# Banks, order and engine split of the last batch in a decoder layer with local cross attention

## What was changed

It acts on the last batch alone (`b == B - 1`), and on the order of the tail from where batch 30 nears the end of its cross attention. The steps of batch 31 get banks of their own from a table. KV and KXT of batch 31 move ahead of the end of batch 30's cross attention. The steps G, U, HT, D of batch 30 are woven anew between the SX, TX and output steps of batch 31, and the fill steps are counted anew. VectorE takes from GpSimd the rotation sum of the queries, the rounding shift before XQ and that of the second half of the hidden values; it takes from ScalarE the odd TX copies and both scalings of the norms, which read mean and reciprocal directly, so GpSimd no longer computes their bias. The rows of x2 and y3 of batch 31 lie in `px`, which is free by then.

```diff
@@ -60,6 +60,12 @@
              NO=7, PO=7, XQ=7, HT=7, D=7)
 SCORES = (0, 1)
 XSCORES = (5, 6)
+
+LAST_BANKS = {("KV", 0): 0, ("KV", 1): 1, ("KXT",): 0, ("NX",): 4, ("QX",): 2, ("QXT",): 4, ("OX", 0): 2, ("OX", 1): 2, ("BX", 0): 0, ("BX", 1): 1,
+              ("NO",): 2, ("PO",): 4, ("HT", 0): 7, ("HT", 1): 4, ("D", 0): 2, ("D", 1): 3}
+LAST_BANKS.update({("TX", s, e): 3 + e for s in range(4) for e in range(2)})
+LAST_BANKS.update({(kind, n): (5, 6, 0, 1)[2 * (n % 2) + (kind == "U")] for kind in "GU" for n in range(4)})
+LAST_XSCORES = (0, 1)
...
@@ -256,14 +262,17 @@
...
         (31, 'T', 12), (29, 'D', 0), (30, 'TX', 2, 1), (29, 'HT', 1), (30, 'TX', 3, 0), (29, 'D', 1), (30, 'TX', 3, 1),
-        (30, 'OX', 1), (31, 'T', 13), (30, 'BX', 0), (31, 'T', 14), (30, 'BX', 1), (31, 'T', 15), (30, 'NO'),
-        (31, 'O', 3), (30, 'PO'), (31, 'fill', 0, 6), (31, 'KV', 0), (31, 'fill', 0, 10), (31, 'KV', 1), (31, 'W', 1), (30, 'XQ'), (31, 'fill', 0, 4), (31, 'NX'), (30, 'G', 0),
-        (30, 'U', 0), (31, 'QX'), (30, 'G', 1), (30, 'U', 1), (31, 'fill', 0, 8), (31, 'KXT'), (31, 'fill', 0, 8), (31, 'QXT'), (30, 'fill', 0, 4), (30, 'G', 2), (30, 'U', 2),
-        (30, 'G', 3), (30, 'U', 3), (31, 'fill', 0, 11), (31, 'SX', 0), (31, 'fill', 0, 14), (31, 'SX', 1), (31, 'fill', 0, 4), (31, 'TX', 0, 0), (31, 'TX', 0, 1), (30, 'HT', 0),
-        (31, 'SX', 2), (31, 'fill', 0, 4), (31, 'TX', 1, 0), (31, 'TX', 1, 1), (31, 'SX', 3), (31, 'OX', 0), (31, 'TX', 2, 0), (30, 'D', 0),
-        (31, 'TX', 2, 1), (30, 'HT', 1), (31, 'TX', 3, 0), (30, 'D', 1), (31, 'fill', 0, 6), (31, 'TX', 3, 1), (31, 'fill', 0, 3), (31, 'OX', 1), (31, 'fill', 0, 4), (31, 'BX', 0),
-        (31, 'fill', 0, 4), (31, 'BX', 1), (31, 'fill', 0, 5), (31, 'NO'), (31, 'fill', 0, 9), (31, 'PO'), (31, 'fill', 0, 64), (31, 'XQ'), (31, 'fill', 0, 2), (31, 'G', 0), (31, 'U', 0), (31, 'fill', 0, 8), (31, 'G', 1), (31, 'U', 1),
-        (31, 'fill', 0, 8), (31, 'G', 2), (31, 'U', 2), (31, 'fill', 0, 12), (31, 'G', 3), (31, 'U', 3), (31, 'fill', 0, 16), (31, 'HT', 0), (31, 'fill', 0, 9), (31, 'D', 0), (31, 'fill', 0, 8), (31, 'HT', 1), (31, 'fill', 0, 8), (31, 'D', 1),
+        (30, 'OX', 1), (31, 'KV', 0), (31, 'T', 13), (30, 'BX', 0), (31, 'T', 14), (31, 'KV', 1), (30, 'BX', 1),
+        (31, 'T', 15), (30, 'NO'), (31, 'O', 3), (30, 'PO'), (31, 'KXT'), (31, 'W', 1), (31, 'fill', 3, 5), (30, 'XQ'),
+        (31, 'NX'), (31, 'fill', 3, 6), (30, 'G', 0), (30, 'U', 0), (31, 'QX'), (30, 'G', 1), (31, 'fill', 3, 12),
+        (31, 'QXT'), (30, 'U', 1), (31, 'fill', 3, 3), (31, 'SX', 0), (31, 'fill', 2, 12), (31, 'SX', 1), (31, 'TX', 0, 0),
+        (31, 'TX', 0, 1), (30, 'G', 2), (30, 'U', 2), (31, 'SX', 2), (31, 'TX', 1, 0), (31, 'TX', 1, 1), (30, 'G', 3),
+        (30, 'U', 3), (31, 'SX', 3), (31, 'OX', 0), (31, 'TX', 2, 0), (31, 'TX', 2, 1), (31, 'fill', 7, 4), (31, 'TX', 3, 0),
+        (31, 'TX', 3, 1), (31, 'OX', 1), (30, 'HT', 0), (31, 'BX', 0), (31, 'BX', 1), (31, 'fill', 5, 4), (31, 'NO'),
+        (30, 'D', 0), (30, 'HT', 1), (31, 'PO'), (30, 'D', 1), (31, 'fill', 5, 42), (31, 'XQ'), (31, 'fill', 3, 2),
+        (31, 'G', 0), (31, 'U', 0), (31, 'G', 1), (31, 'U', 1), (31, 'fill', 3, 8), (31, 'G', 2), (31, 'U', 2),
+        (31, 'fill', 3, 8), (31, 'G', 3), (31, 'U', 3), (31, 'fill', 3, 16), (31, 'HT', 0), (31, 'fill', 3, 8), (31, 'D', 0),
+        (31, 'fill', 3, 8), (31, 'HT', 1), (31, 'fill', 5, 4), (31, 'D', 1),
     ],
     "dve": [
         (29, 'SX', 3), (30, 'CS'), (28, 'D', 0), (30, 'R', 15), (31, 'kT'), (28, 'HT', 1), (31, 'S', 0), (30, 'mask'),
...
         (31, 'R', 9), (29, 'HS', 0), (29, 'U', 2), (31, 'S', 5), (30, 'QXT'), (29, 'U', 3), (31, 'O', 1), (31, 'S', 6),
-        (31, 'R', 10), (31, 'R', 11), (31, 'R', 12), (30, 'SX', 0), (31, 'W', 0), (29, 'HS', 1), (30, 'SX', 1),
-        (31, 'S', 7), (29, 'HC', 0), (30, 'SX', 2), (29, 'HT', 0), (29, 'HC', 1), (31, 'R', 13), (31, 'R', 14),
-        (31, 'R', 15), (30, 'SX', 3), (31, 'CS'), (29, 'D', 0), (29, 'HT', 1), (29, 'D', 1), (29, 'ZS'), (31, 'mask'),
-        (31, 'O', 2), (30, 'BX', 0), (30, 'BX', 1), (30, 'OS'), (30, 'NO'), (31, 'O', 3), (30, 'PO'), (30, 'FS'),
-        (31, 'KV', 0), (30, 'QN'), (31, 'KV', 1), (30, 'QC'), (31, 'W', 1), (30, 'XQ'), (31, 'YS'), (31, 'NX'),
-        (30, 'U', 0), (31, 'QX'), (30, 'U', 1), (31, 'KXT'), (30, 'HS', 0), (30, 'U', 2), (31, 'QXT'), (30, 'U', 3),
-        (30, 'HS', 1), (31, 'SX', 0), (30, 'HC', 0), (31, 'SX', 1), (30, 'HT', 0), (30, 'HC', 1), (31, 'SX', 2),
-        (31, 'SX', 3), (30, 'D', 0), (30, 'HT', 1), (30, 'D', 1), (30, 'ZS'), (31, 'BX', 0), (31, 'BX', 1), (31, 'OS'),
-        (31, 'NO'), (31, 'PO'), (31, 'FS'), (31, 'QN'), (31, 'QC'), (31, 'XQ'), (31, 'U', 0), (31, 'U', 1), (31, 'HS', 0),
-        (31, 'U', 2), (31, 'U', 3), (31, 'HC', 0), (31, 'HS', 1), (31, 'HT', 0), (31, 'HC', 1), (31, 'D', 0),
-        (31, 'HT', 1), (31, 'D', 1), (31, 'ZS'),
+        (31, 'R', 10), (31, 'R', 11), (31, 'R', 12), (30, 'SX', 0), (31, 'W', 0), (29, 'HS', 1), (30, 'SX', 1), (31, 'S', 7),
+        (29, 'HC', 0), (30, 'SX', 2), (29, 'HT', 0), (29, 'HC', 1), (31, 'R', 13), (31, 'R', 14), (31, 'R', 15),
+        (30, 'SX', 3), (31, 'CS'), (29, 'D', 0), (29, 'HT', 1), (29, 'D', 1), (29, 'ZS'), (31, 'mask'), (31, 'O', 2),
+        (31, 'KV', 0), (30, 'BX', 0), (30, 'BX', 1), (31, 'KV', 1), (30, 'OS'), (30, 'NO'), (31, 'O', 3), (30, 'PO'),
+        (30, 'FS'), (31, 'KXT'), (30, 'QN'), (30, 'QC'), (31, 'W', 1), (31, 'YS'), (30, 'XQ'), (31, 'NX'), (30, 'U', 0),
+        (31, 'QX'), (31, 'QXT'), (30, 'U', 1), (31, 'SX', 0), (30, 'HS', 0), (31, 'SX', 1), (31, 'TX', 0, 1), (30, 'U', 2),
+        (31, 'SX', 2), (31, 'TX', 1, 1), (30, 'U', 3), (31, 'SX', 3), (31, 'TX', 2, 1), (30, 'HC', 0), (30, 'HS', 1),
+        (31, 'TX', 3, 1), (30, 'HT', 0), (31, 'BX', 0), (31, 'BX', 1), (31, 'OS'), (30, 'HC', 1), (31, 'NO'), (30, 'D', 0),
+        (30, 'HT', 1), (31, 'PO'), (31, 'FS'), (30, 'D', 1), (30, 'ZS'), (31, 'X2'), (31, 'QN'), (31, 'QC'), (31, 'XQ'),
+        (31, 'U', 0), (31, 'U', 1), (31, 'HS', 0), (31, 'U', 2), (31, 'U', 3), (31, 'HC', 0), (31, 'HS', 1), (31, 'HT', 0),
+        (31, 'HC', 1), (31, 'D', 0), (31, 'HT', 1), (31, 'D', 1), (31, 'ZS'), (31, 'out'),
     ],
     "act": [
         (29, 'TX', 1, 1), (29, 'SX', 2), (29, 'OX', 0), (29, 'TX', 2, 0), (30, 'T', 13), (31, 'kT'), (29, 'TX', 2, 1),
         (29, 'SX', 3), (29, 'TX', 3, 0), (30, 'T', 14), (31, 'qT', 1), (29, 'TX', 3, 1), (31, 'S', 0), (29, 'OX', 1),
-        (30, 'T', 15), (31, 'S', 1), (31, 'Q', 0, 2), (30, 'O', 3), (31, 'T', 0), (28, 'out'), (29, 'NO'),
-        (31, 'Q', 1, 2), (31, 'T', 1), (31, 'S', 2), (29, 'X2'), (31, 'qT', 2), (31, 'V'), (31, 'T', 2), (31, 'T', 3),
-        (31, 'S', 3), (31, 'O', 0), (31, 'T', 4), (30, 'NX'), (29, 'G', 0), (31, 'T', 5), (31, 'S', 4), (29, 'G', 1),
-        (31, 'qT', 3), (31, 'T', 6), (31, 'C'), (29, 'G', 2), (31, 'T', 7), (31, 'O', 1), (31, 'T', 8), (29, 'G', 3),
-        (31, 'S', 5), (31, 'T', 9), (31, 'S', 6), (30, 'SX', 0), (30, 'TX', 0, 0), (31, 'T', 10), (30, 'TX', 0, 1),
-        (30, 'SX', 1), (31, 'T', 11), (30, 'TX', 1, 0), (31, 'S', 7), (30, 'TX', 1, 1), (30, 'SX', 2), (30, 'OX', 0),
-        (30, 'TX', 2, 0), (30, 'SX', 3), (30, 'TX', 2, 1), (30, 'TX', 3, 0), (30, 'TX', 3, 1), (31, 'O', 2),
-        (31, 'T', 12), (30, 'OX', 1), (31, 'T', 13), (31, 'T', 14), (31, 'T', 15), (30, 'NO'), (31, 'O', 3), (29, 'out'),
...
@@ -338,8 +347,19 @@
 EMPTIED.update({("KV", t): ("vx_ready", t) for t in range(TT)})
 
 
-def holds(kind, bank):
-    return bank in (XSCORES if kind == "SX" else SCORES if kind == "S" else (RAW,) if kind in ("load_xT", "load_ctxT") else (BANKS.get(kind),))
+def home(batch, kind, *args):
+
+    return LAST_BANKS.get((kind, *args), BANKS.get(kind)) if batch == B - 1 else BANKS.get(kind)
+
+
+def xscores(batch):
+    return LAST_XSCORES if batch == B - 1 else XSCORES
+
+
+def holds(batch, kind, args, bank):
+    if kind in ("SX", "S"):
+        return bank in (xscores(batch) if kind == "SX" else SCORES)
+    return bank == (RAW if kind in ("load_xT", "load_ctxT") else home(batch, kind, *args))
 
 
 FILL = max(x[0] for steps in BODY.values() for x in steps) + 1
...
@@ -353,7 +373,11 @@
 def freed(sem, bank, steps, n):
 
     for batch, *step in reversed(steps[:n]):
-        if holds(step[0], bank) or (step == ["prep", 5] and bank == 7):
+        if holds(batch, step[0], step[1:], bank) or (step == ["prep", 5] and bank == 7):
+            if batch == B - 1 and step[0] == "TX":
+
+                _, s, e = step
+                return (sem["pTx_last"], s + 1) if e else (sem["pTx_ready"], batch * COUNT["pTx_ready"] + s + 1)
             name, k = EMPTIED[tuple(step)]
...
@@ -490,6 +515,7 @@
         z_bias = sb("z_bias", [P, TT])
         f_neg = sb("f_neg", [P, TT])
         z_neg = sb("z_neg", [P, TT])
+        x2_last = px[:].rearrange("p s h n -> p (s h n)")[:, 0:TT * D].rearrange("p (t n) -> p t n", t=TT)
         y3 = x2
 
...
@@ -680,8 +706,9 @@
```

(96 more changed lines are left out.)

1 line of the change is left out of this document (removed), and 19 rows, old and new, of the table TAIL.

## The program it belongs to

```python
attn = q @ k.T / 8 + slopes * rel ; y = softmax(attn) @ v @ Wo
x = layernorm(x + y)
# cross attention; _proj(t) = ln(t) @ W.T + bias, rotary on bq, bk
p = einsum('bhnqd,bhnkd->bhnqk', bq, bk) / 4      # windows of 64, keys of this and the last window
a = softmax(where(mask & (cell_q == cell_k), p, finfo.min))
x = layernorm(x + _proj(a @ bv, ln_o, w_o))
# feed-forward
act_quant(x): round(x * 127 / max|x|) / (127 / max|x|)
h = silu(act_quant(x) @ wg.T) * (act_quant(x) @ wu.T)   # the kernel writes silu with a tanh
out = layernorm(x + act_quant(h) @ wd.T)
```

## Baseline

| | us |
|---|---|
| time before, median of 3 | 2233.26 (2232.71 to 2235.64) |
| profiled execution, own time | 2231.77 |
| its span | 2230.0 |

### Its profile

One profiled execution on the slowest core, in us unless ns is written; L12 is line 12 of the kernel. 1 busy time (PEld: TensorE's weight loads), 2 busy tenths in 40 slices (PEclk: granted clock), 3 DMA queues, 4 the chain that ended last, 5 costly groups with the idle time before them and its releaser, 6 DMA issues. The chain is left out here.

```text
span 2230.0 us, 58875 instructions
## 1 busy us (share of the span) xinstructions
PE 2155.6 (97%) x19819; PEld 1671.1 (75%) x19819; DVE 1950.3 (87%) x7968; ACT 1704.1 (76%) x4754; POOL 1424.6 (64%) x1678
## 2 busy tenths in 40 slices
PE   7899999999999999999999999999999999999987
PEld 6677777777787777777777777777777777777755
DVE  5779988999988899998899998889999888999874
ACT  4687778887778888777888777788877788887743
POOL 2566766666776666776666677666667666667631
PEclk9999999999999999999999999999999999999999
DMA  4010111111110110111111111111011101101100
GB/s 164 11 34 25 37 27 33 28 35 28 36 37 23 34 31 25 37 37 30 30 28 36 26 37 37 25 35 28 25 37 37 38 23 28 37 25 37 32 16 10
DMA packets 85400, 74.69 MB, mean 33 GB/s; under 512 B 18544, under 2 KB 79344, under 8 KB 85104
## 3 DMA queue, kind: packets, MB, share of 16 engines
q1 hardware_dynamic: 85104, 70.93, 11.9%
HBM read 45.72 MB, written 8.39 MB: 24 GB/s over the span
## 5 line engine op out<-in xcount | busy, mean ns | idle before, releaser
L1404 POOL TENSOR_TENSOR prob<-prob,precs 128x512 f32<-128x512 f32 x512 | 528.8, 1040 | 561.8 <-DVE precs L1017 557.6
L1312 ACT ACTIVATE prob<-prob,nmax 128x256 f32<-128x256 f32 x1024 | 509.0, 505 | 45.1 <-DVE nmax L1010 45.1
L1010 DVE CUSTOM_DVE_ANT_0 prob<-bank,alibi 128x256 f32<-128x256 f32 x1024 | 371.2, 418 | 23.4 <-PE bank L728 23.1
L1319 ACT COPY pT<-bank 128x512 f32<-128x512 f32 x512 | 303.4, 593 | 55.8 <-PE bank L617 55.5
L617 PE MATMUL bank<-ident,prob 128*128 128x128 f32 x2048 | 316.6, 277 | 4.0 <-ACT pT L1319 3.0
L1336 ACT ACTIVATE px<-px,nmx 128x128 f32<-128x128 f32 x1024 | 313.9, 400 | 4.8 <-DVE nmx L1119 4.8
L617 PEld LDWEIGHTS bank<-ident,prob 128*128 128x128 f32 x2048 | 231.3, 141 | 56.5 <-issue 38.1
L747 PE MATMUL bank<-pT,v_sb 128*64 128x256 f32 x2048 | 249.8, 386 | 3.4 <-DVE qq_lo L1001 3.1
L1119 DVE CUSTOM_DVE_ANT_0 px<-bank,mask 128x128 f32<-128x128 f32 x1024 | 226.3, 286 | 4.8 <-PE bank L807 3.0
L747 PEld LDWEIGHTS bank<-pT,v_sb 128*64 128x64 f32 x2048 | 136.2, 136 | 100.9 <-issue 39.3
L1312 ACT ACTIVATION_READ_ACCUMULATOR prob<-prob,nmax 128x1 f32 x1024 | 199.5, 195 | 0.0
(11 more groups left out here) (216 smaller groups left out, 6028.9 us busy)
## 6 DMA issues: line engine op xcount, KB each, us to landing
raw<-in_xT SPq DMA_DIRECT2D x32, 256.0 KB, 2.9
xtok<-in_x SPq DMA_DIRECT2D x32, 256.0 KB, 2.9
kx_tok<-in_ctx SPq DMA_DIRECT2D x32, 256.0 KB, 3.0
raw<-in_ctxT SPq DMA_DIRECT2D x32, 256.0 KB, 2.9
kx<-k_sin SPq DMA_DIRECT2D x256, 32.0 KB, 2.0
vs<-vx SPq DMA_DIRECT2D x64, 128.0 KB, 2.3
out_y<-x SPq DMA_DIRECT2D x32, 256.0 KB, 3.1
cellk<-in_cell SPq DMA_DIRECT2D x32, 64.0 KB, 3.8
```

The costliest lines, as they stand in the source:

```text
L1010: v.tensor_tensor_reduce(out=prob[:, (2 * p + q) % SLOTS, c, :], in0=psum[SCORES[c]][:, q * L:(q + 1) * L], in1=alibi[:, p % 2, :], scale= ...
L1312: nc.scalar.activation(prob[:, (2 * p + q) % SLOTS, c, :], prob[:, (2 * p + q) % SLOTS, c, :], ACT.Exp, bias=nmax[:, i:i + 1], scale=-1.0, ...
L1319: nc.scalar.copy(pT[:, p % 2, :, :, q * P:(q + 1) * P].rearrange("p c k n -> p (c k) n"), bank[:].rearrange("p (c n) -> p c n", c=4)).then ...
L1404: g.tensor_tensor(prob[:, n % SLOTS, :, :], prob[:, n % SLOTS, :, :], precs[:, 2 * n:2 * n + 2].unsqueeze(2).to_broadcast([P, 2, L]), ALU. ...
```

## Measured

New time over old: 0.9971, so close to no change.

The changed kernel takes 2226.89 us (median of 7 runs, 2223.59 to 2229.41) against 2233.45 us (7 runs, 2232.71 to 2235.64) of the kernel before. The ratio is 0.9971 with a 95% interval of 0.9962 to 0.9980: 6.6 us faster. The profiled execution took 2227.83 us, its span is 2226.0 us.

A forecast was written before the change was run, and what follows sets the result against it. Only the last batch sets the end, as one dependent chain through the engines, with VectorE limiting its score stage. Saved: 8 us by the last cross output copy, plus 4.2, minus 1, makes 11: 2222 us, range 2216 to 2229.

The forecast's parts named there:

- the wait for bank 7: Last batch's query path: it loses this wait and a GpSimd sum, part of 6 us saved before the first score.
- First term: Up to the last batch's first cross score: with early keys it comes at 2161 us, 6 us saved.
- Second term: First cross score to last cross output copy: 19 us instead of 20.9, VectorE's 16.8 plus 2 of waits; ends at 2180.
- way to no gain: VectorE becomes the chain: 5 us more waits in scores, 5 at woven HT and D, 2233 us; chance of same time 0.09.
- Third term: Behind the last cross output copy: savings of 4.2 us, less 1 us for batch 30's woven steps.
- the separate gate banks: Last batch's feed-forward: separate G banks and the second rounding shift on VectorE together save 1.5 us.
- the last norm: End of the last batch, from 2226.30 us: skipping the bias and scaling on VectorE saves 0.9 us.
- the two output transposes (BX): Behind the last cross output copy: separate banks let both transposes run together, saving 0.9 us.
- batch 30's woven steps: Batch 30's HC, D and HT steps, now in the last batch's stretch, cost 1 us.

## Looking back

### Why the forecast was right, and which terms were too large

The forecast was 2222 us, 11 us less than before, in a range of 2216 to 2229 us. The kernel measured 2226.89 us, 6.6 us less: the direction and the range held, the sum was too large. In the traces the stretch from the last batch's mask step to the end went from 98.3 to 92.6 us, 5.75 us less, and the three terms of the sum (6 us before the first cross score of that batch, 2 from there to the last copy of its cross output, 3.2 behind it) are measured on that stretch.

**Main cause: the keys of the last batch arrive earlier.** The forecast said that the first cross score waited for the DMA of the keys and that moving their steps ahead would remove the wait. That held. Before, the keys' eight DMA issues ran from 2158.25 us for 6.3 us, the queries were ready at 2162.81, and TensorE waited until 2166.06 for the last copy (timelines of SyncE's queue and of TensorE in the kernel before):

```profile
2158.25 6.33 SPq L596 DMA_DIRECT2D kx<-k_sin  x8
```

```profile
2166.06 1.13 PE L800 MATMUL bank<-kx,qx 64*128 64x512 f32 x4 [1.99 <-DMA kx<-k_sin]
```

After, the issues start at 2147.63 us and end at 2153.05, 10 us ahead of the queries (SyncE's queue in the changed kernel):

```profile
2147.63 5.42 SPq L622 DMA_DIRECT2D kx<-k_sin  x8
```

With only these steps put back behind batch 30's cross attention, the first score moved back from 31.1 to 36.1 us after the mask step (35.7 in the kernel before), and the kernel took 2231.2 us, which is not clear of the kernel before (ratio 0.9995, 0.9986 to 1.0003). In the traces 5.2 of the 5.75 us went with it. Of the 5.0 us at the first score, 4.0 are the wait itself; the rest is half clock, to which TensorE fell during that wait, and at which the first score's matmuls took 2.08 us instead of 1.13. The Trainium skill, in DMA: Bandwidth & Descriptors, section Anatomy of one DMA, puts about 2.0 us of fixed cost on a transfer, for DMAs issued from GpSimd; the 32 KB copies here, issued from SyncE, show 2.0 us from issue to landing. Before, the last of the eight was issued at 2163.99 us and the score's matmuls started 2.1 us later, so the last issue set the start.

**The new order needs the new banks.** The forecast put "the wait for bank 7" beside the other savings. With the new order and the longer fills in the old banks the kernel took 2249.0 us, 0.7% more than the kernel before (ratio 1.0073, 1.0059 to 1.0086), and the stretch was 23 us longer than with banks of its own: the scores of batch 31 then share their banks with the gate and up products of batch 30, and three of the four score steps wait 1.4 to 2.6 us for them to be read. The clock was at half speed for 10.2 us of that run, and how much of the 23 us that cost is open. What the banks alone would bring in the old order was not tried.

**First term, 6 us before the first score: 4.6.** The forecast left out two costs. The keys' first step (KV) of the last batch, batch 31, now stands ahead of batch 30's last transposes, and moved self attention's output 1.8 us later (17.65 to 19.47 us after the mask step); with the keys' steps put back it was at 17.42. And TensorE stood idle for 4.0 us behind its part of that output, as the fill there is short; its granted clock fell to 1.2 GHz for 3.4 us in the steps that follow. With 77 more fill matmuls in the idle stretches, and so a whole clock in the trace, this term was 5.8 us.

**Second term, 2 us in the score stage: 0.2.** From first score to last output copy the stage took 20.9 us before and 20.7 after, not 19. The work and the waits on VectorE were counted about right: from the first score to the last copy of a transpose (TX) it was busy for 16.1 us (the forecast said 16.8) and waited for 2.2 (2). What was left out is the output step that follows: 2.1 us from the end of that copy to ScalarE's. It starts late, as the last copy was placed behind the row maximum of batch 30 (timelines of ScalarE and VectorE):

```profile
2180.49 0.56 ACT L1406 COPY pTx<-bank 128x512 f32<-128x512 f32 x1
```

```profile
2180.60 1.21 DVE L1258 TENSOR_REDUCE hs<-hh 128x1 f32<-128x1024 f32 x1
...
2182.42 0.68 DVE L1160 COPY pTx<-bank 128x512 f32<-128x512 f32 x1
```

ScalarE has its half at 2181.05; TensorE's transposes of the other half end at 2181.30, and VectorE starts to copy them at 2182.42. TensorE idles 1.9 us meanwhile, and the output step's 48 matmuls then ran at the lower clock, 1.93 us for what took 1.09 us earlier in the same trace. With longer fills the stage took 19.8 us. The forecast's way to no gain, VectorE becoming the chain with some 10 us more of waits, did not come about.

**Third term, 3.2 us behind it: 0.9.** Here, too, the lower clock took most: with longer fills the part is 2.4 us shorter than before instead of 0.9. The other 0.8 us went to the rounding shift of the second half of the hidden values, which the forecast counted, together with the separate gate banks, as a saving of 1.5 us. On VectorE it stands ahead of the copy that the first half's down product waits for (timelines of VectorE, the changed kernel, then the changed kernel with the work given back to GpSimd and ScalarE):

```profile
2212.03 1.21 DVE L1258 TENSOR_REDUCE hs<-hh 128x1 f32<-128x1024 f32 x1
...
2213.97 0.75 DVE L1268 TENSOR_SCALAR hh<-hh,hs 128x1024 f32<-128x1024 f32 x1
2214.64 0.68 DVE L1277 TENSOR_SCALAR hqT<-bank 128x1024 bf16<-128x1024 bf16 x1
```

```profile
2211.58 1.21 DVE L1241 TENSOR_REDUCE hs<-hh 128x1 f32<-128x1024 f32 x1
...
2213.41 0.68 DVE L1257 TENSOR_SCALAR hqT<-bank 128x1024 bf16<-128x1024 bf16 x1
```

Counted from the start of that row maximum, the copy starts at 2.6 us instead of 1.8, and the last norm's statistics at 8.1 instead of 7.3. The last norm, scaled on VectorE without a bias, wins the same 0.8 us back, so the store is issued 11.4 us after the row maximum with either split. The other parts came out near the forecast once the clock was whole: 1.0 us saved where the two output transposes (BX) run together (0.9), 1.1 lost to batch 30's woven steps (1), 0.7 saved at the norm before the feed-forward (0.9) and 1.6 at the gate and up products (1.5, with the shift).

**What the forecast missed as a mechanism is the clock.** It had no term for it, as the kernel before had a whole clock in this stretch until 2227 us. The new order has 142 fill matmuls in the stretch from 2095 us to the end where the old one had 239, and TensorE's clock was at half speed for 13.6 us ahead of the last stage. With 77 more fill matmuls placed in the idle stretches the clock stayed whole in the trace up to the last stage, and the stretch from mask step to end fell from 92.6 to 89.1 us, 9.3 us less than before. The time was 2224.5 us; its interval overlaps with that of the changed kernel, so this part rests on one trace of each. They are not alike: the traced execution with the longer fills was the fastest of five, and three of the five had a mean clock of 0.997 against 0.999 in the traced one. So the 3.5 us are what a whole clock gave in one trace, and by their mean clocks the fills don't bring it in every execution. Why the clock differs from one execution to the next is open. The Trainium skill, in TensorE: Matmul & The Clock Gate, section What's actually happening, describes a gate that passes all or half of the clock's pulses by how busy the array has been. The trace agrees: its clock record holds 1.00 and 0.50 and nothing between, and each fall ahead of the last stage came at or behind an idle stretch of TensorE (figures in the last section).

**The split of work brings 1 to 2 us, and it doesn't show in the time.** The forecast gave it 3.3 us behind the scores with the banks. Alone in the old order it shortened the stretch by 1.8 us (2231.6 us, not clear of before). Given back in the changed kernel, VectorE's new work cost nothing measurable (2227.1 against 2226.9 us); in that trace the clock was whole around the output step, which took 1.1 us instead of 1.9. With longer fills on both sides it was worth 2.0 us up to the last row maximum, of which about 1.0 is no gain of the split: with the work given back the output step started 1.1 us after the end of the last copy, held up by the 16 fill matmuls in front of it, against 0.1 us with the new split. The other 1.0 us are an estimate from the same two traces: 0.6 at the queries, 0.6 at the norm before the feed-forward, and 0.2 lost between the first score and the end of the last copy. At the norm, batch 30's statistics stand in front of the scaling on VectorE, which started 0.3 us after its input from GpSimd was ready, and took 0.73 us for 1.09 on ScalarE.

Open: what an earlier last TX copy, an earlier tanh or the second half's shift back on GpSimd alone would give was not tried, nor which of the lengthened fills is needed.

### What to carry to other kernels

When a stage's last input comes by a row of small DMAs, try first to move the producer of that row ahead, and count the issues (5.4 to 6.3 us for eight here) and not only the landing. A freer order needs PSUM banks to match: the same order took 23 us more in shared banks. Work moved to another engine helps only if it doesn't stand ahead of something the chain waits for: one shift moved to VectorE cost 0.8 us here. And after rewriting the order of a tail, look at the granted clock by stretch before judging the order: in the traces half clock took back 3.5 of 9.3 us here.

### What the runs showed of the hardware

- In the changed kernel TensorE's clock fell to half at about 2154.2, 2181.5 and 2202.0 us. Ahead of the falls the engine was busy for 0.95 of 5.2 us, 1.3 of 3.0 us and 0.65 of 3.0 us. The second fall came 0.2 us after the engine had gone idle, behind 11.0 us in which it was busy for 7.9. The matmuls behind that fall took 1.5 to 1.7 times as long as the same ones at a whole clock.
- The eight kernels of this study, one trace each, run the same order up to the last batches and reached the same step up to 3.7 us apart (2131.46 to 2135.13 us); why is open. That is more than most parts of this change are worth, so the stretches here are counted from that step.
- Eight copies of 32 KB inside SBUF took 5.4 to 6.3 us to issue one after another on SyncE's queue, and a median of 2.0 us from issue to landing.
